# Experts by routed tiles: tokens scattered to DRAM rows by expert, run in tiles of 128, and gathered back, with VectorE copying the outputs from PSUM

## The edit

The router's picks are counted on TensorE (a matmul with a triangle of ones gives each token's rank within its expert), and VectorE turns the ranks into row numbers: each expert's tokens fill whole tiles of 128 rows, at most 23 tiles (`SLOTS`) in a batch. GpSimd scatters the normalized tokens, one row each and twice, to those rows in DRAM by indirect DMA; SyncE loads them back in pairs of tiles. TensorE transposes a tile (ENTER), and HIDDEN and EXPERT run on tiles of 128 tokens with the weights of the tile's owner, which SyncE loads at an address read from a register, three buffers deep. VectorE copies the outputs from PSUM to SBUF, SyncE writes them to DRAM, GpSimd gathers for each token its two rows, and VectorE adds them, weighted. The places of all tokens in the plan are new numbers as well (those tables are left out of the diff). `onT` and `z2` no longer share the buffers of `hid`; `y_rows` serves as scratch for the slot arithmetic.

```diff
+ROW_BUFS = 3
+W_BUFS = 3
+HID_BUFS = 4
 HW = DK * DK + DK
...
+SLOTS = 2 * TILES + EXPERTS - 1
+SLOT_PAIRS = (SLOTS + 1) // 2
...
 def expert_tokens(b):
 
-    e0 = b * EXPERTS
-    for c in range(FC):
-        yield (HIDDEN, e0, c)
-    for e in range(EXPERTS):
-        for q in range(FC):
-            yield (EXPERT, e0 + e, q)
-            if e + 1 < EXPERTS:
-                yield (HIDDEN, e0 + e + 1, q)
+    q0, n0 = b * SLOT_PAIRS, b * SLOTS
+    yield (ENTER, q0, 0)
+    for q in range(SLOT_PAIRS):
+        yield (HIDDEN, n0 + 2 * q, 0)
+        if q:
+            yield (EXPERT, q0 + q - 1, 0)
+        if 2 * q + 1 < SLOTS:
+            yield (HIDDEN, n0 + 2 * q + 1, 0)
+        if q + 1 < SLOT_PAIRS:
+            yield (ENTER, q0 + q + 1, 0)
+    yield (EXPERT, q0 + SLOT_PAIRS - 1, 0)
+    for stage in (GATHER, COMBINE):
+        for j in range(HT):
+            yield (stage, b, j)
+
+
+def tiles_of(q):
+
+    b, p = q // SLOT_PAIRS, q % SLOT_PAIRS
+    return range(SLOTS * b + 2 * p, SLOTS * b + min(2 * p + 2, SLOTS))
 
 
...
+        scattered = after + ROUTE_AT[-1][2]
+        for q in range(ROW_BUFS):
+            yield scattered + 0.01, (LOAD_TILES, SLOT_PAIRS * b + q, 0)
+        for n in range(W_BUFS):
+            yield scattered + 0.02, (LOAD_EXPERT, SLOTS * b + n, 0)
+        for (stage, i, j), step in zip(expert_tokens(b), EXPERTS_AT):
+            yield after + step, (stage, i, j)
+            if stage == ENTER and i + ROW_BUFS < SLOT_PAIRS * (b + 1):
+                yield after + step + EXPERT_LOAD, (LOAD_TILES, i + ROW_BUFS, 0)
+            if stage == EXPERT:
+                yield after + step + EXPERT_LOAD, (WRITE_ROWS, i, 0)
+                for n in tiles_of(i):
+                    if n + W_BUFS < SLOTS * (b + 1):
+                        yield after + step + EXPERT_LOAD, (LOAD_EXPERT, n + W_BUFS, 0)
...
-            def load_expert(ei):
-                need(sp, freed["acc_step"], FC * (ei - 1))
-                sp.dma_start(w1_buf[ei % 2][:, :], w1_dram[ei % EXPERTS]).then_inc(w_loaded[ei % 2], 16)
-                sp.dma_start(w2_buf[ei % 2][:, :, :], w2_dram[ei % EXPERTS]).then_inc(w_loaded[ei % 2], 16)
+            def load_tiles(q):
+                b, p = q // SLOT_PAIRS, q % SLOT_PAIRS
+                n = len(tiles_of(q))
+                sp.wait_ge(scattered, 16 * 2 * TILES * (b + 1))
+                need(sp, freed["ht_ready"], q - ROW_BUFS + 1)
+                sp.dma_start(rows_in[q % ROW_BUFS][:, 0:n, :],
+                             z_dram[2 * P * p:2 * P * p + n * P, :].rearrange("(t p) d -> p t d", p=P))\
+                    .then_inc(rows_loaded[q % ROW_BUFS], 16)
+
+            def load_expert(n):
+                b, i = n // SLOTS, n % SLOTS
+                before = n - W_BUFS
+                sp.wait_ge(owner_ready, b + 1)
+                if before >= 0:
+                    sp.wait_ge(freed["y_ready"], SLOT_PAIRS * (before // SLOTS) + before % SLOTS // 2 + 1)
+                e = sp.value_load(owner[0:1, b % 2, i:i + 1], min_val=0, max_val=EXPERTS - 1)
+                sp.dma_start(w1_buf[n % W_BUFS][:, :], w1_dram[bass.ds(e * D, D), :]).then_inc(w_loaded[n % W_BUFS], 16)
+                sp.dma_start(w2_buf[n % W_BUFS][:, :, :], w2_dram[bass.ds(e, 1)].rearrange("a p c d -> p (a c) d"))\
+                    .then_inc(w_loaded[n % W_BUFS], 16)
+
+            def write_rows(q):
+                b, p = q // SLOT_PAIRS, q % SLOT_PAIRS
+                n = len(tiles_of(q))
+                sp.wait_ge(freed["y_ready"], q + 1)
+                for j in range(HT):
+                    need(sp, gathered[j], 64 * b)
+                sp.dma_start(y_dram[2 * P * p:2 * P * p + n * P, :].rearrange("(t p) d -> p t d", p=P),
+                             rows_out[q % 2][:, 0:n, :]).then_inc(rows_written[q % 2], 16)
 
...
+            sp.wait_ge(rows_clear, 1)
+            for half in range(2):
+                sp.dma_start(z_dram[SLOT_PAIRS * P * half:SLOT_PAIRS * P * (half + 1), :].rearrange("(t p) d -> p t d", p=P),
+                             y_rows[:, :, :, :].rearrange("p k t d -> p (k t) d")[:, 0:SLOT_PAIRS, :]).then_inc(rows_cleared, 16)
...
+            def scatter(b, j):
+                if j == 0:
+                    pool.wait_ge(freed["pos_ready"], b + 1)
+                    pool.wait_ge(z2_ready, b + 1)
+                    need(pool, freed["ht_ready"], SLOT_PAIRS * b)
+                    if b == 0:
+                        pool.wait_ge(rows_cleared, 32)
+                for k in range(2):
+                    for t in (2 * j, 2 * j + 1):
+                        pool.indirect_dma_start(
+                            out=z_dram[:, :], out_offset=bass.IndirectOffsetOnAxis(ap=row_at[:, b % 2, k, t:t + 1], axis=0),
+                            in_=z2[:, t, :], in_offset=None).then_inc(scattered, 16)
+
+            def gather(b, j):
+                if j == 0:
+                    for slot_buf in range(2):
+                        pool.wait_ge(rows_written[slot_buf], 16 * (SLOT_PAIRS // 2) * (b + 1))
+                pool.wait_ge(owner_ready, b + 1)
+                for k in range(2):
+                    for t in (2 * j, 2 * j + 1):
+                        pool.indirect_dma_start(
+                            out=y_rows[:, k, t, :], out_offset=None, in_=y_dram[0:SLOTS * P, :],
+                            in_offset=bass.IndirectOffsetOnAxis(ap=row_at[:, b % 2, k, t:t + 1], axis=0))\
+                            .then_inc(gathered[j], 16)
 
...
+                elif stage == ENTER:
+                    bank = job.take(act)
+                    n = len(tiles_of(i)) * P
+                    act.activation(ht[i % 2][:, 0:n], bank[:, 0:n], ACT.Identity, bias=c2_col, scale=g2_col)\
+                        .then_inc(freed["ht_ready"], 1)
                 elif stage == HIDDEN:
                     bank = job.take(act)
-                    e = i % EXPERTS
-                    act.activation(hid[i % 2][:, :, j, :], bank[:, 0:2 * HALF].rearrange("p (a n) -> p a n", a=2), ACT.Relu,
-                                   bias=b1_cols[:, e * FC + j:e * FC + j + 1]).then_inc(freed["hid_ready"], 1)
+                    b, n = i // SLOTS, i % SLOTS
+                    if n == 0:
+                        act.wait_ge(owner_ready, b + 1)
+                    if i >= HID_BUFS:
+                        before = i - HID_BUFS
+                        act.wait_ge(freed["y_ready"], SLOT_PAIRS * (before // SLOTS) + before % SLOTS // 2 + 1)
+                    for c in range(FC):
+                        ins = act.activation(hid[i % HID_BUFS][:, c, :], bank[:, c * P:(c + 1) * P], ACT.Relu,
+                                             bias=b1_tile[:, b % 2, n, c:c + 1])
+                    ins.then_inc(freed["hid_ready"], 1)
...
+            def slots_of(b, bank):
+
+                n_of = bank[:, TILES * EXPERTS:(TILES + 1) * EXPERTS]
+                ranks = bank[:, 0:TILES * EXPERTS].rearrange("p (t e) -> p t e", e=EXPERTS)
+                need(dve, combined, HT * b)
+                if b == 0:
+                    dve.wait_ge(rows_cleared, 32)
+                link(nc.vector.tensor_tensor(over[:, :, :], n_of.unsqueeze(2).broadcast_to([P, EXPERTS, TILES]),
+                                             steps8[:, :].unsqueeze(1).broadcast_to([P, EXPERTS, TILES]), ALU.is_gt))
+                link(nc.vector.tensor_reduce(n_tiles[:, :], over[:, :, :], X_AXIS, ALU.add))
+                link(nc.vector.tensor_tensor(prior[:, :, :], n_tiles[:, :].unsqueeze(1).broadcast_to([P, EXPERTS, EXPERTS]),
+                                             below[:, :, :], ALU.mult))
+                link(nc.vector.tensor_reduce(first_tile[:, :], prior[:, :, :], X_AXIS, ALU.add))
+                link(nc.vector.scalar_tensor_tensor(slot[:, :, :],
+                                                    first_tile[:, :].unsqueeze(1).broadcast_to([P, TILES, EXPERTS]),
+                                                    float(P), ranks, ALU.mult, ALU.add))
+                link(nc.vector.tensor_tensor(slot_of[:, :, :, :], pick[:, :, :, :],
+                                             slot[:, :, :].unsqueeze(1).broadcast_to([P, 2, TILES, EXPERTS]), ALU.mult))
+                link(nc.vector.tensor_reduce(slot_f[:, :, :], slot_of[:, :, :, :], X_AXIS, ALU.add))
+                for j in range(HT):
+                    need(dve, gathered[j], 64 * (b - 1))
+                nc.vector.tensor_scalar(row_at[:, b % 2], slot_f[:, :, :], -1.0, None, ALU.add)\
+                    .then_inc(freed["pos_ready"], 1)
+
+            def owners(b):
+
+                link(nc.vector.tensor_tensor(end_tile[:, :], first_tile[:, :], n_tiles[:, :], ALU.add))
+                link(nc.vector.tensor_tensor(past[:, :, :], iota_slots[:, :].unsqueeze(2).broadcast_to([P, SLOTS, EXPERTS]),
+                                             end_tile[:, :].unsqueeze(1).broadcast_to([P, SLOTS, EXPERTS]), ALU.is_ge))
```

(132 more changed lines are left out.)

90 lines of the change are left out of this document (56 added, 34 removed), and 8 rows, old and new, of the table EXPERTS_AT.

## What the kernel has to compute

```python
def _L0_ffn_ref(x, ...):
    ...
    x = x + o @ w_o + b_o                       # after the softmax attention
    h = _layernorm(x, ln2_g, ln2_b).reshape(B * S, D)
    logits = h @ gate_w + gate_b                # 8 experts
    topv, topi = jax.lax.top_k(logits, 2)
    gw = jax.nn.softmax(topv, axis=-1)
    ew = jnp.sum(jax.nn.one_hot(topi, E, dtype=h.dtype) * gw[..., None], axis=1)
    hid = jax.nn.relu(jnp.einsum('td,edf->etf', h, W1) + b1[:, None, :])      # 128 -> 512
    out_e = jnp.einsum('etf,efd->etd', hid, W2) + b2[:, None, :]              # 512 -> 128
    moe = jnp.einsum('etd,te->td', out_e, ew)
    return x + moe.reshape(B, S, D)
```

## The kernel as it stood

| | |
|---|---|
| time, median of 3 runs | 1734.09 us (1728.5 to 1735.28) |
| profiled execution: its time, its span | 1733.3 us, 1731.6 us |
| TensorE busy | 1485.0 us, 86% |
| VectorE busy | 1209.2 us, 70% |
| ScalarE busy | 788.2 us, 46% |
| GpSimd busy | 412.9 us, 24% |
| DMA | 50.84 MB, mean 29 GB/s |
| chain that ended last | PE 64%, DVE 24%, issue 4%, ACT 3% |

### One profiled run, no edit

The page is one execution under the profiler, slowest core; times in us unless marked ns, Lnnn a source line. Parts: engine busy times, 40 slices in busy tenths (PEclk is TensorE's granted clock), DMA queues, the critical chain, the costliest instruction groups (busy, mean ns, idle before and its releaser), DMA issues.

```text
span 1731.6 us, 24602 instructions
## 1 busy us (share of the span) xinstructions
PE 1485.0 (86%) x8749; PEld 712.7 (41%) x8749; DVE 1209.2 (70%) x2836; ACT 788.2 (46%) x1521; POOL 412.9 (24%) x532
## 2 busy tenths in 40 slices
PE   2278879889999999879999999878999999689994
PEld 1111211234444445324544444434444445456663
DVE  3478997887777676897777776887676673754444
ACT  0046656655444555445455455544455555222221
POOL 5200220022141421232141322222221222243233
PEclk9568997889999999989999999988999999799998
DMA  1310211000110200100020200100000100000010
GB/s 34 90 42 13 62 34 38 11 10 10 41 49 23 65 22 22 35 10 22 19 59 22 71 22 23 35 10 23 13 22 24 32 13 13 25 22 16 25 37 12
DMA packets 59149, 50.84 MB, mean 29 GB/s; under 512 B 6883, under 2 KB 48788, under 8 KB 59028
## 3 DMA queue, kind: packets, MB, share of 16 engines
q1 hardware_dynamic: 59028, 49.27, 9.8%
HBM read 34.17 MB, written 14.68 MB: 28 GB/s over the span
## 4 chain that ended last, share of the span: by engine, by line
PE 64%; DVE 24%; issue 4%; ACT 3%; DMA 2%; POOL 2%; SPq 1%; POOLq 0%; DVEq 0%; ACTq 0%
PE psum L1067 62%; DVE mx L895 10%; DMA qs<-mrows 2%; ACT ebuf L679 1%; DVE acc L1055 1%; ACT hid L698 1%; DVE prodr L813 1%; DVE hid L996 1%; DVE sg_e L1061 1%; SPq L498 1%; DVE on L842 1%; DVE rtmp L765 0%; DVE rs L766 0%; DVE rtmp L764 0%; DVE prod L813 0%
## 5 line engine op out<-in xcount | busy, mean ns | idle before, releaser
L895 DVE TENSOR_REDUCE mx<-psum 128x2 f32<-128x1024 f32 x512 | 614.2, 1221 | 133.6 <-PE psum L1067 125.3
L679 ACT ACTIVATE ebuf<-psum 128x512 f32<-128x512 f32 x1024 | 544.2, 597 | 307.6 <-PE psum L1067 304.7
L1067 PE MATMUL psum<-ks,qs 48*128 48x512 bf16 x1024 | 218.4, 411 | 83.4 <-DVE mx L895 49.2
L1067 PE MATMUL psum<-ebuf,vbuf 128*32 128x512 f32 x2048 | 289.2, 642 | 0.0
L1067 PE MATMUL psum<-w_buf,hid 128*128 128x128 f32 x2048 | 261.7, 282 | 7.3 <-ACT hid L698 3.8
L1067 PEld LDWEIGHTS psum<-w_buf,hid 128*128 128x128 f32 x2048 | 245.1, 194 | 50.4 <-issue 18.6
L1067 PE MATMUL psum<-qs,ks 51*128 51x512 bf16 x1024 | 242.8, 402 | 25.0 <-DMA qs<-mrows 11.8
L1067 PE MATMUL psum<-h2T,w_buf 128*128 128x512 f32 x512 | 248.6, 609 | 8.6 <-DVE sc L921 1.8
L698 ACT ACTIVATE hid<-psum,cols 128x1024 f32<-128x1024 f32 x128 | 142.6, 1114 | 243.3 <-PE psum L1067 243.3
L1055 DVE SCALAR_TENSOR_TENSOR acc<-psum,ew,acc 128x128 f32<-128x128 f32 x256 | 77.8, 346 | 147.8 <-PE psum L1067 145.1
L1067 PEld LDWEIGHTS psum<-qs,ks 51*128 51x128 bf16 x1024 | 61.4, 95 | 230.3 <-ACT ebuf L679 142.8
(11 more groups left out here) (193 smaller groups left out, 1470.2 us busy)
## 6 DMA issues: line engine op xcount, KB each, us to landing
w_buf<-in_L_ffn_W_dram SPq DMA_DIRECT2D x64, 256.0 KB, 3.0
qk_parts<-parts SPq DMA_DIRECT2D x96, 128.0 KB, 2.4
qs<-qk_parts SPq DMA_DIRECT2D x64, 96.0 KB, 2.2
ks<-qk_parts SPq DMA_DIRECT2D x64, 96.0 KB, 2.2
xin<-in_L_attn_x_dram SPq DMA_DIRECT2D x8, 256.0 KB, 2.8
fin<-in_L_attn_x_dram SPq DMA_DIRECT2D x4, 512.0 KB, 5.5
out_dram<-fin SPq DMA_DIRECT2D x4, 512.0 KB, 3.2
qs<-mrows SPq DMA_DIRECT2D x64, 6.0 KB
```

Source lines behind the costliest of these rows:

```text
L679: act.activation(ebuf[:, g % 2, 2 * half + hd, :], score[n % SCORE_BANKS][:, :], ACT.Exp, scale=ATT_SCALE).then_inc(exp_done, 1)
L895: nc.vector.tensor_reduce(mx[:, j % 2, :, j // 2], bank[:, 0:2 * HALF].rearrange("p (a n) -> p a n", a=2), X_AXIS, ALU.max).then_inc(freed ...
L1067: return pe.matmul(dst, lhsT, rhs, start=first, stop=last, **kw)
```

## Expected

VectorE was to replace TensorE as the bound of the middle stages. 1734 - 135 (three middle stages) - 49 (last stage) = 1550, and 5 back for clearing rows in DRAM: 1555 us, between 1490 and 1640.

## Timing with the edit

The kernel now needs 4.3% less time.

The changed kernel takes 1657.43 us (median of 4 runs, 1654.62 to 1660.84): 0.9565 of the time before (95% interval 0.9537 to 0.9592), 77 us less. That lies outside the predicted range of 1490 to 1640 us.

What follows compares the result with a forecast made beforehand.

Steps and rivals of the forecast that it cites:

- forecast: 47: Middle stage, TensorE: 184 hidden-layer and 184 output instructions at 0.128 us take about 47 us, with transposes and ranks about 54.
- I estimate 180 us, 49 less: Last stage: TensorE drops to about 125 us, VectorE has 123, a serial path is new; 180 us, 49 less.
- the serial path: Last stage, new: ranks, 16 scatters, loads, 12 pairs of tiles, writes, 16 gathers, combining; no size of its own.
- VectorE as the bound: Middle stages: VectorE hardly gains, about 22 us go and 18 come; it stays near 284 us and becomes the bound.
- A stage of 338 us was forecast: Middle stage: 284/0.84 = 338 us, 45 less than before, 135 over three.
- a fill of 84%: Middle stages: VectorE's busy share, taken from attention alone, where TensorE and VectorE were both busy only 83%.
- TensorE at 277 us: Middle stage: TensorE falls by 72 us to about 277, below VectorE's 284.
- The rival: Indirect transfers hold GpSimd some 5 us each; stages stay near 384, last grows by 80, about 1810 us; slower: chance 0.06.
- 5 us were forecast: Start of the kernel: clearing the rows in DRAM gives back 5 us.

## Afterwards

### Why the prediction was right in direction and wrong in size

**The main cause of the gain.** That the kernel becomes faster, and by which work, was right. Running 23 tiles of 128 tokens instead of all 64 pairs of expert and token tile takes the experts' matmuls on TensorE from 126.4 to 49.4 us in a middle stage (forecast: 47). The three middle stages fall from 384 to 351 us each: 99 us, more than the whole gain of 76 in the span. When the hidden-layer matmuls of these stages were issued twice, 20.5 us of TensorE's time put back into each lengthened it by 16 us. The kernel missed the forecast of 1555 us by 102. In its profiled execution the last stage is 75 us longer than forecast, the three middle stages together 36, and the start 8 shorter.

**The step that failed: the last stage.** The prediction wrote "I estimate 180 us, 49 less" for the stretch that took 229 us, after it had listed the serial path (ranks, scatters, loads, pairs of tiles, writes, gathers, combining), and gave that path no sum. The last stage, with its tail, went from 245 to 272 us. Three things stand on its path.

1. *Weights.* Tiles run in pairs, but there are three weight buffers, and a buffer comes free only when the outputs of its pair have been copied. So the second tile of each next pair waits for copy, register load and 3 us of transfer, and a pair takes 11.7 us. With four buffers it took 9.8 and the last stage 251 us, 21 less; without any later load it took 9.5 and the stage 245 us, 26 less. The prediction listed the loads, but not a wait in every pair. Below that lies TensorE's own work: without the loads it was busy 95 of the 112 us of the experts' part.
2. *Indirect transfers.* The 16 scatters and 16 gathers of a batch follow each other every 1.25 us on GpSimd, 20 us and more for each set, in the open at both ends of the experts. With 4 and 4 of them the last stage took 243 us, 29 less. Of this 11 us came out of the routing, where no scatter or gather of its own batch runs: VectorE executes the plan in its order, and its additions for the batch before, waiting for that batch's gathers (5.21 and 3.00 us), stood between the first steps of the routing.
3. *The choice of rows.* In the kernel before, the hidden layer could start once the normalized tokens were transposed, and the choice of experts ran beside it. Now the first tile waits for the choice, the ranks and the row numbers: from the logits (1423.6 us) to the end of the row numbers (1441.0 us) 17 us pass on the path. This is read from the trace; no run took it away.

The four buffers and the fewer transfers were not tried together; that their 21 and 29 us add up is only argued.

**The middle stages: VectorE as the bound.** A stage of 338 us was forecast, from 284 us of VectorE at a fill of 84%, with TensorE at 277 us and in its shadow. The stages took 351 us with 291, 290 and 269 us of VectorE. The first two are filled to 83%, near the forecast, but the third, with 21 us less of VectorE's work, is as long and filled to 77%: the near match of the fill is in part luck. 30 us more work on VectorE made a stage 30 us longer, as for a bound. But the 20.5 us of added hidden-layer matmuls made a stage 16 us longer, as much as TensorE's whole busy time grew (16.4 us), and moving 4.9 us of copies off VectorE to ScalarE shortened a stage by less than 1 us. So TensorE was not in the shadow: both engines stand on the path, and neither is busy for more than 88% of a stage. In the chain that ended last, TensorE's matmuls hold 41% of the second middle stage (64% before) and the row maxima on VectorE 17% (10.5% before). TensorE has 308 us a stage, not 277, though the experts' part is nearly as forecast; the scores' unchanged matmuls alone take 13 us more in the second one, at a granted clock of 0.89 instead of 0.96. The Trainium skill ("TensorE: Matmul & The Clock Gate", Part 1) says that the array's clock falls to half when it has been idle. The trace agrees in the last stage's routing, where TensorE is busy 24 of 57 us and the mean granted clock is 0.55, near the lower of its two levels (1.2 and 2.4 GHz). That the clock is what the middle stages lack to the forecast fits in size, but no run isolated it.

**The rival** that the prediction named, indirect transfers that hold GpSimd for 5 us each, did not come about: each holds it for 0.96 to 1.02 us on average, and even with three quarters of them gone the middle stages fell by only 4 us each.

**The start.** 5 us were forecast for clearing the rows in DRAM. The first stage ends 3 us earlier than before; the clearing is issued at 19 us and runs beside the setup.

### What to carry to other kernels

When a dense part is replaced by a routed one, sum the serial path of the stage that has nothing beside it, item by item (choice and ranks, scatter, loads, each group of tiles, gather): here what stands ahead of and behind the experts grew by 85 us, against a saving of 59 in the experts' own part. Where work is taken in groups of tiles and its operands come free by the group, count the buffers by groups: with tiles in pairs and three weight buffers each pair waited for a transfer (11.7 us a pair), and with four, two whole pairs, it took 9.8 us. In a plan that each engine executes in order, a wait placed ahead of independent work delays that work as well, so the consumer of a late result is better placed behind the start of the next chain; that order was not tried here.

### What the runs showed of the hardware

An indirect transfer of 128 rows of 512 bytes occupies GpSimd for 0.96 us (scatter) or 0.94 us (gather) at the median, and the next one starts 1.25 us after it. It lands 2.2 us (scatter) or 2.5 us (gather) after issue. The Trainium skill ("DMA: Bandwidth & Descriptors", Anatomy of one DMA) has a fit of 2.0 us plus bytes / 436e3 for a DMA from that queue. An estimate by it for these 64 KB is 2.15 us; the scatter's median agrees, the gather's is 0.35 us above.

Small operations of VectorE took up to eleven times as long when GpSimd was at work. The row numbers (128 x 16 elements) take 174 ns in the first batch and 1944 ns in the last, where they run beside GpSimd's last multiplication and addition for the batch before. First that instruction over all four batches (ns: shortest, median, longest), then the last batch:
```profile
L1009 DVE TENSOR_SCALAR row_at<-slot_f x4: 174/1944/1945, 388.8 to 1439.1; 128x16 uint32<-128x16 f32 x4
```
```profile
1436.23 2.34 POOL L778 TENSOR_TENSOR sg_e<-sg_e,s_all 128x1024 f32<-128x1024 f32 x1
...
1436.78 1.94 DVE L1004 TENSOR_TENSOR y_rows<-pick,y_rows 128x128 f32<-128x128 f32 x1
1438.65 2.34 POOL L781 TENSOR_TENSOR fin<-fin,sg_e 128x1024 f32<-128x1024 f32 x1
1438.75 0.29 DVE L1006 TENSOR_REDUCE slot_f<-y_rows 128x16 f32<-128x128 f32 x1
1439.08 1.94 DVE L1009 TENSOR_SCALAR row_at<-slot_f 128x16 uint32<-128x16 f32 x1
```
The two long ones (L1004 and L1009) end within 0.15 us of GpSimd's instruction; the reduction between them, with one input, took its 0.29 us while GpSimd was at work. The Trainium skill ("SBUF — State Buffer", Who interferes with whom) says that the two engines share a port pair, which the one that starts first holds for the whole instruction, and that a GpSimd instruction that reads SBUF contends in this way with VectorE instructions with two SBUF inputs, and GpSimd with VectorE's copies and scalar operations in two-port modes, but never with a reduction. The trace agrees: GpSimd's instructions had started 0.55 and 0.43 us before these two. About 3.4 us of the last stage's routing went this way (1.65 + 1.77 over the 0.29 and 0.17 us of the first batch), and busy time of VectorE contains such waits.
